# A first batch projected within the attention loop, and a shared expert from high and low halves

### Which function is being tuned?

```
def _L0_attn_ref(x, ...):                    # x: 2 x 512 x 256, float32
    ...                                      # 16 heads, ALiBi bias, causal softmax
    out = jnp.einsum('bhqk,bhkd->bhqd', attn, v)
    out = out.transpose(0, 2, 1, 3).reshape(B, S, D)
    return out @ wo + bo
...
def _layernorm(x, axis=-1, eps=1e-05):
    m = jnp.mean(x, axis=axis, keepdims=True)
    v = jnp.var(x, axis=axis, keepdims=True)
    return (x - m) / jnp.sqrt(v + eps)
...
        def _moe_forward(...):               # L0 feed-forward, D = 256, F = 512
            router_logits = x @ router_w.T   # 8 experts, one is chosen for each token
            ...                              # the chosen expert's output, gated
            shared = _silu_mul(x @ shared_gate_up) @ shared_down
            return (routed + shared).reshape(b, s, d)
```

### What was edited?

The output projection of batch 0 (turned, copied, multiplied, added) goes into groups 4 and 5 of the loop through the same ring of banks, and the mean and variance of batch 0 into group 6. Behind the loop stay the normalisation of batch 0 and all of batch 1. The shared expert is no longer part of the stream of tiles: it runs in 8 steps of 128 features and 512 tokens. Its weights, its input and its hidden values are split into a high part (rounded to fp32r) and a low part (the rest), and each product is the sum of high by high, high by low and low by high; the hidden values come out with the features on the partitions, so they need no transposes. GpSimd splits the weights within the loop. Transposes of batch 1, the routing product, ranks, gated rows and slots lie between the steps of the shared expert. The stacks of the attention are laid out by batch, so that batch 0's space takes the split weights.

```diff
 
+        with ExitStack() as only_b:
+            made = sets(only_b, [
+                ("SX_high1", 0, [KD, S]), ("SX_low1", 1024, [KD, S]), ("SH_high", 27648, [2, S]), ("SH_low", 28672, [2, S]),
+                ("WS_high", 29696, [W0_SLOT]), ("WS_low", 29696 + W0_SLOT, [W0_SLOT]),
+                ("SX_high0", 35840, [KD, S]), ("SX_low0", 36864, [KD, S])])
...
                 RING.append(("out", G - 1))
+            if (G, j) in WITHIN:
...
+            def turn_first(k):
+
+                use = ("turned", k)
+                pe.wait_ge(sem("a_taken"), TAKEN["out", 3])
+                ring_free(use)
+                for i in range(QT):
+                    ins = nc.tensor.transpose(PS[:, ring_bank(use), i * P:(i + 1) * P], AO[:, i, k * P:(k + 1) * P],
+                                              ident[:, :])
+                ins.then_inc(sem("a_filled"), 1)
+
+            def project_tokens(tiles, bank):
+
+                for t in tiles:
+                    for k in range(KD):
+                        ins = nc.tensor.matmul(PS[:, bank, t % 2 * D:(t % 2 + 1) * D], XT[:, k, t * P:(t + 1) * P],
+                                               W_A[3][:, k, :], start=k == 0, stop=k == KD - 1)
+                return ins
+
+            def project_first(half):
+
+                use = ("projected", half)
+                pe.wait_ge(sem("a_taken"), TAKEN["turned", 1])
+                pe.wait_ge(sem("w_o0"), 16)
+                ring_free(use)
+                project_tokens((2 * half, 2 * half + 1), ring_bank(use)).then_inc(sem("a_filled"), 1)
...
+                if (G, j) in WITHIN:
+                    what, at = WITHIN[G, j]
+                    (turn_first if what == "turned" else project_first)(at)
...
-            pe_transpose_tokens(pe, AO, "a_taken", lambda t: TAKEN["out", 4 * (t // QT) + 3])
-            pe.wait_ge(sem("xT_ready"), 2)
-            pe.wait_ge(sem("w_o0"), 16)
-            for t in range(TT):
-                for k in range(KD):
-                    ins = nc.tensor.matmul(PS[:, 4 + t // 2, t % 2 * D:(t % 2 + 1) * D], XT[:, k, t * P:(t + 1) * P],
-                                           W_A[3][:, k, :], start=k == 0, stop=k == KD - 1)
-                ins.then_inc(sem("a_proj"), 1)
+            pe_transpose_tokens(pe, AO, "a_taken", lambda t: TAKEN["out", GROUPS - 1], batches=(1,))
+            pe_transpose_tokens(pe, X, "x_ready", lambda t: t + 1, batches=(0,))
+            pe.wait_ge(sem("xT_ready"), 1)
+            for half in range(2):
+                project_tokens((QT + 2 * half, QT + 2 * half + 1), 6 + half).then_inc(sem("a_proj"), 1)
...
+            def copy_turned(k):
+
+                use = ("turned", k)
+                dve.wait_ge(sem("a_filled"), RING_AT[use] + 1)
+                nc.vector.tensor_copy(XT[:, k, 0:S], PS[:, ring_bank(use), :]).then_inc(sem("a_taken"), 1)
+
+            def add_first(half):
+
+                use, tiles = ("projected", half), slice(2 * half, 2 * half + 2)
+                dve.wait_ge(sem("a_filled"), RING_AT[use] + 1)
+                dve.wait_ge(sem("x_plus_bo"), 1)
+                nc.vector.tensor_tensor(R[:, tiles, :], PS[:, ring_bank(use), :].rearrange("p (t n) -> p t n", t=2),
+                                        X[:, tiles, :], ALU.add).then_inc(sem("a_taken"), 1)
...
+                if (G, j) in WITHIN:
+                    what, at = WITHIN[G, j]
+                    (copy_turned if what == "turned" else add_first)(at)
+                if (G, j) == STATS_AT:
+                    dve.wait_ge(sem("a_taken"), TAKEN["projected", 1])
+                    row_stats(dve, own, 0)
...
-            dve.wait_ge(sem("x_plus_bo"), 1)
-
-            def add(c):
-                for t in range(QT * c, QT * (c + 1), 2):
-                    dve.wait_ge(sem("a_proj"), t + 2)
-                    own.step(nc.vector.tensor_tensor(
-                        R[:, t:t + 2, :], PS[:, 4 + t // 2, :].rearrange("p (t n) -> p t n", t=2),
-                        X[:, t:t + 2, :], ALU.add))
-
-            dve_norm(dve, own, 1, add)
...
-                for k in range(KD):
-                    ins = nc.tensor.matmul(PS[:, 4, t * E0:(t + 1) * E0], XT[:, k, t * P:(t + 1) * P], rw0[:, k, :],
-                                           start=k == 0, stop=k == KD - 1)
-            ins.then_inc(sem("b_routing"), 1)
+            def route():
+
+                pe.wait_ge(sem("route_in"), 32)
+                pe.wait_ge(sem("xT_ready"), 3)
+                for t in range(TT):
+                    for k in range(KD):
+                        ins = nc.tensor.matmul(PS[:, 6, t * E0:(t + 1) * E0], XT[:, k, t * P:(t + 1) * P], rw0[:, k, :],
+                                               start=k == 0, stop=k == KD - 1)
+                ins.then_inc(sem("b_routing"), 1)
+
+            def shared_up(n):
+
+                c, f, p = n // 4, n % 4, n % 2
+                if f == 0:
+                    pe.wait_ge(sem("sx_low"), c + 1)
+                if n == 0:
+                    pe.wait_ge(sem("ws_low"), 2)
+                for g in range(2):
+                    wait(pe, sem("b_silu" if g == 0 else "b_h"), n - 1)
+                    for at, (w, x) in enumerate(PRODUCTS):
+                        for k in range(KD):
+                            col = (k * 2 + g) * F0 + f * P
+                            ins = nc.tensor.matmul(PS[:, 2 * g + p, :], WS_HL[w][:, col:col + P], SX_HL[c][x][:, k, :],
+                                                   start=at == 0 and k == 0, stop=at == 2 and k == KD - 1)
+                    ins.then_inc(sem("b_gate" if g == 0 else "b_up"), 1)
+
+            def shared_down(n):
+
+                c, f, p = n // 4, n % 4, n % 2
+                pe.wait_ge(sem("b_ht"), n + 1)
+                if f == 0:
+                    wait(pe, sem("b_y"), QT * c)
+                for i in range(QT):
+                    for at, (h, w) in enumerate(PRODUCTS):
+                        col = KD * 2 * F0 + f * D
+                        ins = nc.tensor.matmul(PS[:, 4 + i // 2, i % 2 * D:(i % 2 + 1) * D],
+                                               SH_HL[h][:, p, i * P:(i + 1) * P], WS_HL[w][:, col:col + D],
+                                               start=f == 0 and i % 2 == 0 and at == 0, stop=f == 3 and at == 2,
+                                               skip_group_check=True)
+                ins.then_inc(sem("b_down"), 1)
 
             def rank():
...
+            shared_up(0)
+            shared_up(1)
+            pe_transpose_tokens(pe, X, "x_ready", lambda t: t + 1, batches=(1,), bank=4)
+            shared_down(0)
+            route()
+            for n in range(2, TT):
+                shared_up(n)
+                if n == 4:
                     rank()
-                    return
-                turn_h(n - 1, 1 - p, half - (1 - p))
-                if isinstance(n, int) and n == 2:
-                    pe.wait_ge(sem("b_routing"), SLOTS)
-                if not (isinstance(n, int) and n < 2):
-                    down(n - 2, p, at)
-
-            pe.wait_ge(sem("w_shared0"), 32)
-            stream(pe, step)
+                shared_down(n - 1)
+            shared_down(TT - 1)
+            turn_x(TT, 0, TT // 2)
+            stream(pe, step, start=TT)
...
+            def copy_xT(nth, c, bank):
+
+                act.wait_ge(sem("tokens_turned"), nth)
+                nc.scalar.activation(XT[:, :, c * S:(c + 1) * S], PS[:, bank:bank + 2, :], ACT.Copy)\
+                    .then_inc(sem("xT_ready"), 1)
+
+            def root(c):
+
+                act.wait_ge(sem("var_ready"), c + 1)
+                nc.scalar.activation(sd[:, QT * c:QT * (c + 1)], var[:, QT * c:QT * (c + 1)], ACT.Sqrt, bias=eps5[:, :])\
+                    .then_inc(sem("sd_ready"), 1)
+
+            def x_high(c):
+
+                act.wait_ge(sem("xT_ready"), c + 2)
+                if c == 1:
+                    act.wait_ge(sem("ws_low"), 2)
+                nc.scalar.activation(SX_HL[c][0][:, :, :], XT[:, :, c * S:(c + 1) * S], ACT.Copy).then_inc(sem("sx_high"), 1)
+
+            def silu(n):
+
+                act.wait_ge(sem("b_gate"), n + 1)
+                wait(act, sem("b_h"), n - 1)
+                nc.scalar.activation(SG[:, n % 2, :], PS[:, n % 2, :], ACT.Silu).then_inc(sem("b_silu"), 1)
+
+            def h_high(n):
+
+                act.wait_ge(sem("b_h"), n + 1)
+                wait(act, sem("b_down"), n - 1)
+                nc.scalar.activation(SH_HL[0][:, n % 2, :], HB[:, n % 2, :], ACT.Copy).then_inc(sem("b_hturned"), 1)
+
+            act.wait_ge(sem("eps_set"), 2)
+            load_table(ACT.Sqrt)
+            root(0)
+            copy_xT(1, 1, 2)
+            copy_xT(2, 0, 0)
+            x_high(0)
+            root(1)
+            silu(0)
+            copy_xT(3, 1, 6)
+            h_high(0)
+            silu(1)
+            x_high(1)
+            h_high(1)
+            silu(2)
+            h_high(2)
```

(206 more changed lines are left out.)

27 lines of the change are left out of this document (6 added, 21 removed).

### What does the profiler show before the change?

How to read it: one execution, slowest core, us unless ns; L and a number is a source line. 1 busy time by engine, 2 the same in 40 slices (tenths; PEclk the granted TensorE clock), 3 DMA queues, 4 the chain that set the end, 5 groups by cost and what they waited for, 6 DMA issues and landing times. The chain is left out here.

```text
span 1061.8 us, 15645 instructions
## 1 busy us (share of the span) xinstructions
PE 975.9 (92%) x5461; PEld 714.2 (67%) x5462; DVE 622.1 (59%) x1314; ACT 405.9 (38%) x850; POOL 320.5 (30%) x399
## 2 busy tenths in 40 slices
PE   9799899999769988789999999999998789999994
PEld 4445556665423445578888888888887568888883
DVE  4767161222154556867777778777767565545455
ACT  4246622122116023345555555455554232222222
POOL 4321002000141735134344344334413133343320
PEclk9989989999979999999999999999999999999998
DMA  7935551011230000011211111121010124333411
GB/s 219 269 105 180 202 179 50 21 44 49 66 134 17 1 2 31 1 40 41 79 42 41 40 41 41 40 79 42 12 40 16 45 72 148 116 104 105 128 51 40
DMA packets 40643, 78.88 MB, mean 74 GB/s; under 512 B 5833, under 2 KB 25433, under 8 KB 40505
## 3 DMA queue, kind: packets, MB, share of 16 engines
q1 hardware_dynamic: 35736, 67.98, 19.9%
q0 software_dynamic: 3024, 8.31, 2.4%
q10 hardware_dynamic: 1808, 1.62, 0.6%
HBM read 68.59 MB, written 9.24 MB: 73 GB/s over the span
## 5 line engine op out<-in xcount | busy, mean ns | idle before, releaser
L1639 POOL CAST WP_high<-A 128x256 fp32r<-128x256 f32 x128 | 53.0, 414 | 237.8 <-DVE rinv L1425 231.5
L1325 ACT ACTIVATE A<-PS,negmax 128x128 f32<-128x128 f32 (+3 forms) x128 | 67.7, 529 | 130.1 <-DVE negmax L1419 130.1
L1641 POOL TENSOR_TENSOR WP_low<-A,WP_high 128x256 fp32r<-128x256 f32 x128 | 98.9, 773 | 10.3
L1530 ACT ACTIVATE A<-PS 128x512 f32<-128x512 f32 x50 | 29.8, 598 | 143.1 <-PE PS L1570 143.1
L1712 DVE TENSOR_TENSOR A<-PS,A 128x512 f32<-128x512 f32 x44 | 30.4, 691 | 84.9 <-PE PS L1570 80.9
L1570 PE MATMUL PS<-XT_high,W_high 128*128 128x512 f32 x200 | 78.3, 392 | 0.5 <-DVE XT_low L1272 0.5
L1570 PE MATMUL PS<-XT_high,W_low 128*128 128x512 f32 x200 | 78.0, 390 | 0.0
L1570 PE MATMUL PS<-XT_low,W_high 128*128 128x512 f32 x200 | 77.8, 389 | 0.0
L1428 DVE TENSOR_SCALAR A<-A,rinv 128x128 f32<-128x128 f32 (+3 forms) x128 | 74.9, 585 | 4.5
L1663 POOL CAST W_high<-A 128x768 fp32r<-128x768 f32 x25 | 29.9, 1196 | 138.9 <-PE PS L1582 126.2
L1186 PE MATMUL PS<-ident,A 128*128 128x128 f32 x320 | 58.8, 282 | 11.6 <-DVE A L1428 11.4
(11 more groups left out here) (282 smaller groups left out, 2613.3 us busy)
## 6 DMA issues: line engine op xcount, KB each, us to landing
A<-in_w_qkv SPq DMA_DIRECT2D x16, 768.0 KB, 4.3
A<-in_w_chunks SPq DMA_DIRECT2D x25, 384.0 KB, 3.4
A<-in_L_w_gate_up SPq DMA_DIRECT2D x8, 1024.0 KB, 5.1
A<-in_L_w_down SPq DMA_DIRECT2D x8, 512.0 KB, 6.6
A<-in_w_o SPq DMA_DIRECT2D x16, 256.0 KB, 2.7
A<-cw_rows SPq DMA_DIRECT2D x8, 512.0 KB, 4.3
qk_parts<-A SPq DMA_DIRECT2D x8, 384.0 KB, 3.4
A<-qk_parts SPq DMA_DIRECT2D x18, 128.0 KB, 5.6
```

The lines of the kernel that those rows point to most:

```text
L1325: nc.scalar.activation(PB1[:, N % 4, 0:w], PS[:, N % 2, 0:w], ACT.Exp, bias=negmax[:, N % 8:N % 8 + 1], accum_out=rowsum[:, N % 8:N % 8 + ...
L1639: nc.gpsimd.tensor_copy(WP[m % 2][0][:, half], raw).then_inc(sem("d_w_high"), 1)
L1641: nc.gpsimd.tensor_tensor(WP[m % 2][1][:, half], raw, WP[m % 2][0][:, half].bitcast(F32), ALU.subtract)\
```

### How fast was the old version?

| | |
|---|---|
| time, median of 3 | 1062.15 us |
| profiled execution: its time, span | 1063.59 us, 1061.8 us |
| busy over the span | PE 92%, DVE 59%, ACT 38%, POOL 30% |
| output projection on PE (L2026) | 128.55 to 135.72 us |
| routing product on PE (L457) | 143.93 to 149.00 us |
| DVE from logits to gated rows (L572 to L592) | 149.03 to 154.38 us |
| DVE, slots (L600 to L640) | 155.22 to 158.84 us |
| down product of one shared tile (L504) | 1.89 us |
| scatter of rows by GpSimd (L435) | 8 of 0.99 us |

### What was expected?

PE was taken to set the pace: 137 (shared expert's start) + 6.5 (routing product, transposes) + 33 (products) + 10.5 (waits) is 187, plus 3 for the clock 190 against 197, saving 7: 1055.5 us, range 1049.5 to 1062.

### Did it help?

New time over old: 1.0064, so slower.

The changed kernel takes 1069.01 us (median of 4 runs, 1068.09 to 1070.42) against 1062.49 us for the kernel before beside it: ratio 1.0064, interval 1.0045 to 1.0082, so it is slower by 6.5 us. The profiled execution of the changed kernel took 1070.42 us (span 1068.6), that of the kernel before 1063.59 us (span 1061.8).

A forecast was written before the change was run, and what follows sets the result against it.

The forecast's parts named there:

- PE sets the pace, and the loop ends about 4.5 us later with the first batch's projection in it: First loop: PE has almost no gaps, so half the 7.17 us projection and eight transposes move its end to near 130.
- The shared expert starts near 137 us: Behind the loop: remaining projection, transposes and first normalisation need about 7 us, so the shared expert starts 12 us earlier.
- The shared expert's products from halves take 33 us where 44 stood: Shared expert: 96 products of 512 columns, 22 us, and 96 of 256, 11 us, replace 44 and 4 us of debt.
- The new waits are 5, 3.5 and 2 us, 10.5 in all: Shared expert: waits before the first down product (5 us), the fifth (3.5 us) and the first routed tile (2 us).
- The clock costs 3 us: Routing stretch: the clock falls to half when PE has little to do; both waits invite that, adding 3 us.
- A restart of the stream costs nothing: Start of the routed tiles behind the shared expert: the prediction gave no term for restarting the stream.
- What follows moves as a block: Everything behind the start of the routed tiles was to shift together, keeping the saving of 7 us.
- the old kernel's comparable point: Kernel before: first routed tile at 192.56 us, two shared tiles' down products of 1.89 us each still owed: about 197.
- The way in which it could end slower: Loop lengthened by POOL's weight split, and half clock for some 15 us of matmuls around second norm and routing: about 1067 us; slower 0.12.

The follow-up runs named there:

- loop part alone: Against the kernel before, only the first batch's projection and statistics moved into the loop; shared expert still float32 tiles behind the routing product: 1061.6 us, ratio 0.998.

### Why was the prediction wrong?

The forecast was 1055.5 us (1049.5 to 1062), 7 us faster; it measured 1069.01, and 1067.57 in a second series: slower by 0.64% and 0.42%.

**The main cause.** The shared expert's new order leaves PE without work for 4.9 us while the second batch's input is turned, copied and split; around that wait the clock is granted at half (1.2 GHz) for 13.7 us in one trace and 17.1 in the other, and that is when a down product, the routing product and an up step run. With the first hidden tile split ahead of the second batch's input, two small edits of order, the kernel took 1058.59 us (ratio 0.9955 to the kernel before, 0.9935 to 0.9975): the wait fell to 1.0 us, and the stretch from the shared expert's start to the third routed tile took 8.0 us less. With the wait kept but filled by 20 matmuls on a constant tile it took 1063.77 us (1.0009), which takes back 3.5 to 5.8 us of the 4.5 to 6.8 us by which the changed kernel was slower. Taking the wait away instead gave some 5.7 us more. In the traces of the stretch the two shares are about equal, 3.9 us of wait and some 4 of clock. With the other two waits filled as well it took 1061.48 us (0.9985). The kernel before had 18 such constant matmuls in the waits of this stretch, and the change had taken them out.

**Step by step:**

- *PE sets the pace, and the loop ends about 4.5 us later with the first batch's projection in it.* Right: it ends at 129.82 for 124.88 us, 4.9 us later. Of these 1.0 us lie ahead of the loop, whose exponentials start anywhere from 58.0 to 60.75 us in seven traces; the loop itself grew by 3.9 us.
- *The shared expert starts near 137 us.* Right: 137.06 and 137.53 in the two traces, the exact hit in part by luck. Counted from the loop's first exponentials it starts 12.8 us earlier, for the 12 forecast, and the 1.0 us ahead of the loop made up for it. With the loop part alone, the shared expert still in float32 behind the routing product, the kernel took 1061.6 us (0.998), so this part costs nothing.
- *The shared expert's products from halves take 33 us where 44 stood.* Right: an up step takes 2.75 us and a down step 1.42 us at the full clock, 33.4 us for eight of each.
- *The new waits are 5, 3.5 and 2 us, 10.5 in all.* Nearly right: 4.9, 2.8, 0.8 and 2.7 us, 11.2 in all.
- *The clock costs 3 us.* This is the step that failed: the term was far too small. Behind the first wait the down product took 2.7 us for 1.4 at the full clock, the routing product 6.7 for 3.5 and the third up step 4.25 for 2.75; behind the second wait the fifth down step took 2.7 for 1.4 and the sixth up step lost 0.3; behind the third the first routed tile's product took 5.2 for 3.5. That makes 9.3 us. The forecast held 4.6: the 3 us added, and 1.6 that lay in the 5.07 us taken for the routing product, which already ran partly at half clock in the kernel before. So the clock cost 4.7 us more than forecast. The mechanism had been named; its size was given without adding up which products run behind each wait.
- *A restart of the stream costs nothing.* This was left out without a reason. The stream of routed tiles now starts empty, and the first two tiles have no transposes and down products between them that hide the copy of the next tile's input: PE waits 1.7 and 1.2 us before the second and the third. That reading comes from the trace; no run tests it.
- *What follows moves as a block.* Not shown to better than 4 us: from the third routed tile to the end the kernel before takes 857.5 us and the changed kernel 860.6 in one trace and 856.3 in the other. In the first the clock stayed at half longer than in the kernel before at 396, 458 and 844 us (6.8 us each time for 3.4).

**The sum with measured terms:** the forecast had the first routed tile at 190 and took 197 as the old kernel's comparable point, -7. The old point is rather 196.5, as the first routed tile started at 192.56 and the work still owed was 3.9 us (two down products 1.73 us each and four transposes): +0.5. Clock +4.7, restart +2.9, waits +0.7 and 1.9 of small things (the product for the ranks, the first routed tile's transposes, ends of steps that don't overlap) make +3.7: the third routed tile does start at 208.01 for 204.29. The whole execution in that trace was 6.8 us longer; the other 3.1 us lie behind it and did not come back in the second trace.

**The way in which it could end slower,** given as 1067 us with half clock for some 15 us of matmuls, is what happened in the main (20.5 us at half up to the third routed tile), with one half of it wrong: the weight split on POOL hardly lengthened the loop. From its first exponentials to its last transposes the loop takes 69.7 us with the split and 69.3 in the kernel with the loop part alone, which has no split. That 1067 came so near to the measured 1069.01 and 1067.57 is in part luck, as the restart was not in it. Slower had been given a chance of 0.12.

Of the clock, the Trainium skill says on the page "TensorE: Matmul & The Clock Gate", section "Part 1: The HAM clock gate", that the throttled state is the default and that activity releases the throttle; the traces here agree, with a granted clock of 0.50 behind the 4.9 us wait and of 1.00 from 146 to 152 us once matmuls had filled it. The Trainium skill, "FP8 and Floating Point Precision", section "TensorE Precision Notes", gives a true float32 product four passes through the array; the traces agree, as 512 columns of float32 took 0.86 us (3.43 us for the four products of a shared tile) and of fp32r 0.23, a ratio of 3.8, so three products of halves, 0.68 us, are cheaper than one of float32.

### What carries over to other kernels?

Where work is moved so that PE starts earlier, list each wait that the new order gives PE and then the work behind it, and price that work at the slower clock, not only the wait: here swapping the order took 3.9 us off a wait of 4.9 us and gave back 8.0 us in the traces of the stretch. Where an engine takes its steps in program order, as ACT and DVE do here, put the step that the next matmul needs ahead of steps for a later one, even if the later one's input is ready first: the first hidden tile was ready at 143.2 us, but DVE took its low half at 147.85, behind a half for the fifth step. If the old kernel has constant matmuls in its waits, ask where the new order needs them. Before giving up such a change, fill the gap with constant matmuls as a probe: with one wait filled the kernel took 1063.77 us, with its cause removed 1058.59, which tells the price of the clock from that of the wait.

### What did the runs show of the hardware?

- A wait of 2.8 us was followed by 3.4 us of half clock (178.1 to 181.5 us in the changed kernel's first trace) in all four traces in which it stood unfilled. So was the routing product with no wait right ahead of it and one of 1.0 us ahead of the down product before it: 32 matmuls of 8 columns from 144.24 to 147.7 us in the reordered kernel, then half clock for 3.4 us from 148.6. The windows show PE busy for 3.00 us of 3.00 from 143 to 152 us, so only the column of the granted clock tells of it.
- Halves of fp32r with 256 columns start 0.119 us apart at the full clock and 0.213 at the half one. The routing product's matmuls of 8 columns also took nearly twice as long at half: 6.7 us for 3.5.
- The kernel before itself varied from 1059.91 to 1067.21 us over 31 runs. In the traces the loop's exponentials start between 58.0 and 60.75 us, and the lengths of half clock in the later stages differ between two traces of the same kernel (near 400 us 6.8 us in one and 3.4 in the other), so a single trace can't carry a difference of 3 us in stages that weren't touched.
